# Feed-forward stage of a transformer layer: sets of 384 tokens in place of sets of 510

## What was changed

The sizes of the sets are computed anew: 256 tokens first, then ten sets of 384, in place of 272, seven times 510, and 254. That makes 11 sets in place of 9, so 352 steps with a first matmul in place of 288; 32 output blocks in place of 33 (before, the set of 272 has a block of 16 tokens, and each set of 510 one of 126); and 43 blocks of input transposes in place of 33, as a set of 384 needs 386 columns, three blocks of 128 and one of 2. All else in the kernel follows from the list of sizes.

```diff
-    nmid = (T - 256) // 510
-    sizes = [T - 510 * nmid - 254] + [510] * nmid + [254]
+    nmid = (T - 256) // 384
+    sizes = [T - 384 * nmid] + [384] * nmid
     NW = len(sizes)
     t0s = [sum(sizes[:w]) for w in range(NW)]
     DLY = 8
```

## The program it belongs to

```python
# layer 0, per batch item; x is 4096 tokens x 1024
x = x + layernorm(attn(layernorm(x)))          # chunked retention, not touched
x = x + layernorm(ffn(layernorm(x)))

def ffn(x):                                    # D_MODEL 1024, D_HIDDEN 4096
    h = bit_linear(x, w1)                      # int8-like activations, ternary weights
    h = depthwise_conv1d(h, conv_w, conv_b)    # three taps along the tokens
    h = silu(h)
    return bit_linear(h, w2)

def bit_linear(x, w):   # forward value
    # x is scaled per token to 127 / max|x|, rounded, and scaled back;
    # w is rounded to -1, 0, 1 times mean|w|
    return act_quant(x) @ weight_quant(w).T
```

## Where the time went without the edit

| what | value |
|---|---|
| time before, median of 3 runs | 2235.04 us (2234.47 to 2237.34) |
| the profiled execution's own time | 2237.17 us |
| its span on the slowest core | 2235.6 us |
| TensorE matmul busy | 2033.7 us, 91% |
| VectorE busy | 1662.3 us, 74% |
| ScalarE busy | 1306.8 us, 58% |
| first matmul, line 1097, x2304 | 493.0 us busy |
| second matmul, line 1114, x2112 | 495.4 us busy |
| chain that ended last: line 1114, line 1097 | 19%, 17% of the span |

### Its profile

How to read it: one execution, slowest core, us unless ns; L and a number is a source line. 1 busy time by engine, 2 the same in 40 slices (tenths; PEclk the granted TensorE clock), 3 DMA queues, 4 the chain that set the end, 5 groups by cost and what they waited for, 6 DMA issues and landing times. The chain is left out here.

```text
span 2235.6 us, 37827 instructions; the slowest of 8 cores (2217.7 to 2235.6 us)
## 1 busy us (share of the span) xinstructions
PE 2033.7 (91%) x11906; PEld 1039.7 (47%) x11906; DVE 1662.3 (74%) x2409; ACT 1306.8 (58%) x1887; POOL 445.8 (20%) x592
## 2 busy tenths in 40 slices
PE   1899999999899999999983489899999999999997
PEld 0455555444455555555541344345454545454554
DVE  1367767787888888888874387678777878787774
ACT  0467776767666665666651475655555556665540
POOL 1123323232332333323322000000000000000102
PEclk8899999999999999999996699999999999999998
DMA  9955665656564453453444201111222221111123
GB/s 176 178 129 157 161 188 153 201 163 202 161 185 131 137 147 119 135 156 121 131 134 164 93 15 32 28 32 46 47 47 47 48 48 48 43 39 38 41 55 75
DMA packets 88050, 237.61 MB, mean 106 GB/s; under 512 B 9371, under 2 KB 17947, under 8 KB 87599
## 3 DMA queue, kind: packets, MB, share of 16 engines
q1 hardware_dynamic: 70303, 184.86, 25.9%
q0 software_dynamic: 17552, 50.34, 13.7%
HBM read 201.60 MB, written 50.34 MB: 113 GB/s over the span
## 5 line engine op out<-in xcount | busy, mean ns | idle before, releaser
L425 PE MATMUL PS<-WBIG,XT 128*128 128x512 bf16 x3072 | 732.1, 384 | 30.9 <-DMA WBIG<-wv 27.0
L1097 PE MATMUL PS<-XQF,WBIG 128*128 128x512 bf16 (+2 forms) x2304 | 493.0, 358 | 13.9 <-DVE A L1247 13.2
L1114 PE MATMUL PS<-WBIG 128*128 128x512 fp8e4 (+2 forms) x2112 | 495.4, 379 | 5.6 <-DVE WBIG L1253 5.5
L425 PEld LDWEIGHTS PS<-WBIG,XT 128*128 128x128 bf16 x3072 | 291.6, 99 | 333.6 <-issue 47.2
L1223 DVE SCALAR_TENSOR_TENSOR A<-PS,CWB,A 128x510 f32<-128x510 f32 (+2 forms) x288 | 198.0, 688 | 191.4 <-ACT A L1156 191.0
L1097 PEld LDWEIGHTS PS<-XQF,WBIG 128*128 128x128 fp8e4 x2304 | 222.8, 98 | 243.2 <-issue 30.7
L1114 PEld LDWEIGHTS PS<-WBIG 128*128 128x128 bf16 (+2 forms) x2112 | 224.0, 107 | 234.4 <-issue 12.8
L1156 ACT ACTIVATE A<-PS,CWB 128x510 f32<-128x510 f32 (+2 forms) x288 | 209.7, 728 | 209.9 <-PE PS L1097 209.8
L511 PE MATMUL PS<-WBIG,OGT 128*128 128x512 bf16 x1024 | 243.0, 381 | 7.5 <-ACT OGT L637 6.8
L1247 DVE SCALAR_TENSOR_TENSOR A<-PS,CWB,A 128x510 f32<-128x510 f32 (+2 forms) x288 | 198.5, 689 | 17.7 <-DVE A L1223 0.5
L1168 ACT ACTIVATE WBIG<-A 128x510 bf16<-128x510 f32 (+2 forms) x288 | 166.0, 576 | 37.6 <-DVE A L1247 36.3
(11 more groups left out here) (119 smaller groups left out, 2641.4 us busy)
## 6 DMA issues: line engine op xcount, KB each, us to landing
WST<-w1t SPq DMA_DIRECT2D x64, 512.0 KB, 5.7
WST<-w2t SPq DMA_DIRECT2D x64, 512.0 KB, 5.1
XL<-x SPq DMA_DIRECT2D x32, 512.0 KB, 6.7
XS<-x POOLq DMA_DIRECT2D x32, 512.0 KB, 7.6
x1s<-XS SPq DMA_DIRECT2D x32, 512.0 KB, 3.2
FFO<-x1s POOLq DMA_DIRECT2D x24, 512.0 KB, 5.5
y<-FFO SPq DMA_DIRECT2D x24, 512.0 KB, 2.6
CTB<-cq SPq DMA_DIRECT2D x32, 256.0 KB, 2.8
```

The source lines that it names most:

```text
L425: mm = t.matmul(bank(n % 3), XT[:, (b % 2) * D + c * 128: (b % 2) * D + (c + 1) * 128], W[:, c * wm + off:c * wm + off + 512], start=(c == ...
L1097: mm = t.matmul(hbank(st)[:, 0:n2], W1F[:, c * 4096 + k * 128: c * 4096 + (k + 1) * 128], xqf(w, c, 0, n2), start=(c == 0), stop=(c == 7))
L1114: mm = t.matmul(obank(o)[0:m, hf * 512:(hf + 1) * 512], ych(w, c, 128 * j, 128 * j + m), W2F[:, c * 1024 + hf * 512: c * 1024 + (hf + 1) * ...
```

## Timing with the edit

Run time went up by 3.8%.

The change made the kernel slower: 2323.3 us against 2234.76 us as medians of all runs. One of the runs with sets of 384 fell into a slower state of the chip, so the comparisons from here on use fast runs alone, whose medians are 2320.6 us after and 2234.8 us before: 85.8 us more, a ratio of 1.0383 with a 95% interval of 1.0363 to 1.0402. The profiled execution took 2319.41 us, its slowest core 2317.9 us. The prediction was 2310 us within 2290 to 2330.

What follows compares the result with a forecast made beforehand. The prediction took TensorE as the bound where both matmuls run, and a chain of in-order engines in the gaps. Its feed-forward terms summed to 1053 us, 76 us more than before, giving 2310 us, range 2290 to 2330.

Steps and rivals of the forecast that it cites:

- The sum: Feed-forward stage from its first matmul to the end: predicted 1053 us, 76 us more than the 976.7 us before.
- The steps with both matmuls: Feed-forward stage: 232 steps at 3.03 us, 703 us, plus 15 us for transposes.
- the first set: Start of the feed-forward stage: the first set was predicted to take about 50 us.
- the gaps: Eight-step stretches without a second matmul: nine of 20 us, 180 us, and two in the second set, 17.5 and 15 us.
- the end: End of the feed-forward stage: 59.6 us before plus 13.8 us, predicted at 73 us.
- TensorE as the bound where both matmuls run: Feed-forward steps with both matmuls: TensorE sets the pace, 1.72 us plus 1.30 us, 3.03 us a step.
- The size of a gap: First eight steps of a set, without second matmul: estimated 20 us, against 12 us of TensorE work.
- The gap of the second set: Second set, eight steps without a second matmul: predicted 17.5 us, at the pace of ScalarE and VectorE.
- The last eight steps of the second set: Second set's other stretch without a second matmul: predicted 15 us, at the pace of ScalarE and VectorE.
- The lost block: Second matmul: removing the block of 16 tokens, which costs as much as a full one, saves 13.8 us.
- The rival forecast: In the gaps, TensorE's three-step lead hides the chain, each gap costs only 12 us: about 2231 us; chance of faster 0.03.

## Afterwards

### Why the prediction was right

**The main cause.** A set of 384 tokens has three blocks of second matmul, which fill 24 of its 32 steps. In the other eight (a gap) TensorE has only about 12 us of work (eight steps at 1.30 us, the transposes, the spread of the scale), while the engines that run in order need about 20 us to bring the previous set's normalization, the maximum and the scale one after the other. That happened at two places of the kernel before, and happens at the start of each of the ten sets of 384 now. With the same sets of 384 and the second matmul spread over all 32 steps, the kernel took 2251.9 us in place of 2320.6: 69 of the 86 us lost came back. With sets of 510 and their fourth block left out, 96.7 us of matmul work saved only 37.5 us of time. The spreading also took the normalization of a set's last block out of the chain, which alone is worth 23 us; but the chain from the maximum to the scale still lasted 6.8 us (7.4 in a gap of the change), and TensorE, with second matmuls to do, did not wait for it.

**The sum.** The prediction added up 1053 us from the feed-forward stage's first matmul to the end; the profiled execution took 1063.9 us (1254.0 to 2317.9). The steps with both matmuls came out 15 us higher than forecast, and the first set (48.0 against 50), the gaps and the end (71.5 against 73) together some 4 us lower.

**TensorE as the bound where both matmuls run: right, and 2% short.** The prediction put 3.03 us on a step, from eight matmuls of 512 columns at 1.72 to 1.73 us and eight of 386 at 1.30. The timeline after has just these distances. But 24 steps took 76.2 us and not the 74.3 that 24 steps and their transposes make, since TensorE waits 0.38 to 0.89 us at the head of each block until the hidden values are quantized (18.3 us of such waits in the whole stage, 5.5 before). Over the 232 steps it makes the some 15 us by which the term of 718 us (703 and 15 for transposes) was too small, and more than the whole of the 10.6 us between 2310 predicted and 2320.6 measured. The Trainium skill's page "TensorE: Matmul & The Clock Gate", in the section "Wait — 56ns, not 53.3ns?", gives 215.7 ns from start to start for 512 columns at full clock; an estimate by that is 1.726 us for eight, and the trace agrees with 1.73 us.

**The size of a gap: right, with some luck.** The estimate was 20 us, set below the one gap of 23.3 us at 510 tokens without a working of its own. The eight gaps in the sets behind the third took 19.0 to 22.3 us, 160.2 us together, 20.0 in the mean; that the mean hits 20 is partly luck, as the differences between them come from where a lower clock fell, which the prediction did not weigh. The gap of the second set took 17.8 us, 17.5 predicted. The last eight steps of the second set, which also lack a second matmul, and the gap of the third took 33.6 us in one stretch, against 15 and 20 predicted.

**What a gap is made of.** The trace named a chain, and one run took a link out: with the normalization of a set's last block moved eight steps later, the gap went from 19.3 to 15.75 us and the kernel from 2320.6 to 2297.4 us. The normalization costs some 3.5 us a gap in two places: its statistics on VectorE, some 1.5 us, stand ahead of the maximum, and ScalarE, in order, waits 3.06 us for GpSimd's part of it ahead of a tap that the scale stands behind. Without it TensorE's waits for maximum and scale went from 2.31 and 2.74 us to 1.56 and 1.81 us, which the gap keeps; the granted clock in that gap was 1.00 in place of 0.91, so the clock is not what keeps it long.

**The lost block: right, and small.** The block of 16 tokens gave back 13.6 us of the second matmul's busy time against 13.8 predicted. The rival forecast, that TensorE's lead of three steps hides the chain and this saving decides (2231 us), fell at that step: a lead of three steps is 3.9 us of first matmuls, and TensorE still waited 5.05 us in a gap for the maximum and the scale (2.31 and 2.74).

**Smaller pieces as such: not the main cause.** With the second matmul spread, all 352 steps with their instructions unchanged ran at 88.4 us a set, 86.8 of it TensorE. The remaining 16 us above the kernel before go with waits of TensorE that are 17.6 us above those of before, 13.9 of them for quantized values; no run took these apart further.

### What to carry to other kernels

In a pipeline where one stage's work covers another's latency, count for each step what the covering engine has to do: a mean busy share of 91% says nothing of eight steps in which it has 12 us of work and a chain of 20. When the size of a tile is changed, see whether the work that rode beside it still fills every step; if not, spread it evenly before judging the size. A place where the odd case already happens in the trace of before (here two gaps, after the odd first set) prices the change from a measurement; here it put a gap at 20 us, and 20.0 were measured in the mean.

### What the runs showed of the hardware beyond that

A gap here is the eight steps of a set without a second matmul. In each of the eight gaps of 19.0 to 22.3 us, with the same instructions but for a block of transposes in the last, TensorE ran a part of its matmuls at the lower of its two clock levels, 1.2 and 2.4 GHz: the granted clock was 0.77 to 0.92 in the mean. It had waited 2.3 to 2.5 us for the maximum or 2.7 us for the scale just before; no single wait in these gaps was longer than 2.8 us. What the lower clock cost depended on where it fell. In the five gaps of 19.0 to 19.3 us it fell ahead of the wait for the scale: in one of them eight matmuls of 386 columns took 2.78 us and, later, eight took 1.47 us, but the waits behind them took the difference up, and the scale was spread 15.3 us into the gap, as in all eight. In the other three, of 20.7 to 22.3 us, it fell (in one of them for the second time) behind that wait, where sixteen matmuls took 4.15 to 4.91 us in place of 2.78, and these sets were 1.6 to 2.2 us longer than the others (97.1 to 97.7 against 95.5 us). The one of 22.3 us, at 0.77:

```profile
1688.00 2.04 PE L1145 MATMUL PS<-DG,ONESF 128*128 128x512 f32 x2 [2.70 <-DVE DG L1294]
1689.84 4.91 PE L1097 MATMUL PS<-XQF,WBIG 128*128 128x386 bf16 x16
```

So in this execution the lower clock cost about 6 us in these three gaps, an estimate from those differences, and not a large part of the 82 us by which the span grew. The Trainium skill's page "TensorE: Matmul & The Clock Gate", in the section "What's actually happening", says that the default is the throttled clock and that activity releases it; the trace agrees in that the 76.2 us with both matmuls show 1.00 and each of the eight gaps 0.92 or less. But two stretches without a second matmul show 1.00 too: the 33.6 us of the second and third sets, in which TensorE was busy 24.4 us, and the gap of 15.7 us with the last block's normalization moved out, in which it was busy 12.3 us.
